# Staging order in four stages of a graph-attention and expert kernel

## The chip, the cores and the metric

The kernel runs on one core of one Trainium2 chip. The metric is the device time of one execution in microseconds (us); the median of three timed executions of the kernel before is 927.75 us (925.98 to 928.05).

## The reference, cut to what matters

1250 nodes with 512 features go through a graph attention layer and then through a transformer layer whose feed-forward part is a mixture of eight experts that all run. 20000 edges, sorted by target, join the nodes.

```python
for h in range(8):                                  # graph attention, on the layernorm of x
    Wx = xn @ Ws[h] + Wb[h]
    s = leaky_relu(Wx[dst] @ a_w[h, :64] + Wx[src] @ a_w[h, 64:] + a_b[h], 0.2)
    alpha = segment_softmax(s, dst)
    outs.append(segment_sum(alpha[:, None] * Wx[src], dst))
x = x + concat(outs)
hx = layernorm(x) * ln_g + ln_b                     # transformer layer
q, k, v = heads(hx @ Wq), heads(hx @ Wk), heads(hx @ Wv)
q, k = l2norm(q) * 8 * qn_g, l2norm(k) * 8 * kn_g
y = softmax(causal(q @ k.T / 8)) @ v  ->  @ Wo
gate = softmax(y @ gate_W + gate_b)
out = x + sum_e gate[:, e] * (gelu(y @ W1[e] + b1[e]) @ W2[e] + b2[e])
```

## The kernel before, in words

Nodes are padded to 1280 and held as ten tiles of 128. The edges make 156 full tiles of 128 and a tail of 32; thirteen tiles make a group, so there are twelve groups and the tail, thirteen units in all. The program is a sequence of stages. Each is one block of instruction lists, one list for each engine, written out by hand; an engine works its list in order, and the lists meet at semaphores. Between two stages all engines meet at a barrier.

**project_nodes** (0 to 88 us in the trace). For each of the ten tiles TensorE transposes the normed tile (L505) and multiplies it by the weights, each split in a high and a low part (L520, L523). ScalarE copies the product to one of two row buffers (`projected_row`, L369; from tile 2 on it first waits until the store of the row buffer's tile before has landed), splits the next tile (`HT_hi`, L359) and norms another (L354). VectorE multiplies the row by the attention vectors (L453), makes the next tile's low part (`HT_lo`, L442) and sums the products to scores (L458); ScalarE appends the scores to the row and SyncE stores it in the source table in HBM. In the middle of its list VectorE runs `flag_windows`: it finds whether any edge's target lies outside its group's window of 128 nodes (L248 to L254), waits for GpSimd to reduce that over the partitions (L329), and works out the groups' bases and the targets relative to them (L256 to L271). At the end VectorE reduces the scores' range and writes the terms of the window table. GpSimd gathers the first eight tiles of rows (L154, into `G_ahead`) once every row is stored.

**sum_edges** (88 to 298 us). GpSimd gathers the source rows of each edge tile by an indirect DMA (L154), one unit after the other, into four sets of buffers. For each unit VectorE makes two one-hot matrices of the targets: `onehot_T` (L834, node by edge, bf16) from a row of targets, and `onehot` (L838, edge by node, fp32, three tiles to an instruction) by an is_equal of a row 0..127 with the relative targets. TensorE looks up the window's terms (L931) and, from those, VectorE and ScalarE form the exponential weights (L857 to L860, then Exp at L909), VectorE weighs the gathered rows (L867), and TensorE sums them by target with `onehot` (L941). `early` of a unit stands one unit ahead in VectorE's list. The results are added to a table in HBM, and read back as `S`.

**project_heads** (298.5 to 431.6 us). For each tile t: the attention sum is scaled, x1 = x + sum (L1107), statistics (L1109, L1111), root on ScalarE (L1034), norm (L1116); TensorE transposes (L1193), ScalarE applies the affine part (L1041) and the high part (L1045), VectorE the low part (L1121); TensorE projects to V, Q, K in this order (L1209, 36 matmuls per tile, three groups of twelve); ScalarE copies V (L1049) and squares Q and K (L1052); VectorE sums the squares (L1127), ScalarE takes the root (L1056), VectorE inverts (L1130) and scales to unit length (L1133); TensorE transposes the heads (L1220) and VectorE stores Q and K transposed (L1143). `prepare` and `norm` of tile t+2 stand in the turn of tile t; `scale` and `store` of tile t-1 as well, and TensorE transposes the heads of t-1 after all of tile t. Before its loop VectorE makes the three low parts of the weights (L1161). GpSimd scales the sums of tiles 2 and up (L1008) and keeps x1 (L1012).

**attend** (431.6 to 645 us). Per head three chunks of queries (512, 512 and 256 columns), 24 slots in all. Before the softmax the row maxima are wanted, so scores are made twice: `score` (L1543, with the mask at L1546) in pieces for VectorE to take maxima (L1463), two slots ahead; `turn_maxima` (L1552) transposes the maxima, and VectorE writes them as extra rows of the operand (L1449); `keys` (L1562, L1563) makes the scores again, transposed and less the maxima, ScalarE takes the exponentials (L1427), GpSimd masks, and `values` (L1578) multiplies them by V, one slot later. A slot runs over its key tiles kt; in each step the order is keys, the turn of the next slot's maxima at one step, pieces of scores, values of the slot before. At the stage's start ScalarE copies Q once and K twice for head 0 in whole rows of 1280 (L1417 to L1419), VectorE makes the low parts (L1440, L1501), and the first scores follow.

After that combine_heads and run_experts (from about 645 us, the experts from 690 us) follow; the change does not touch them.

## Time and profile before

| what | value |
|---|---|
| median of the timed executions | 927.75 us (925.98 to 928.05, 3 executions) |
| the profiled execution, its own time | 924.97 us |
| its span, first to last instruction | 923.2 us, mean granted TensorE clock 0.922 |
| TensorE matmul (PE) busy | 787.6 us, 85% of the span, 4089 instructions |
| TensorE weight load (PEld) busy | 631.5 us, 68% |
| VectorE (DVE) busy | 509.0 us, 55% |
| GpSimd (POOL) busy | 357.2 us, 39% |
| ScalarE (ACT) busy | 263.7 us, 29% |

The line of TensorE's busy tenths over 40 equal slices of 23.1 us is the quickest way to see the stages:

```
PE   4860799798796588995899999997899999999998
DVE  5780787787785646666745556655425333222233
ACT  3320000000000433343344344443433122333221
POOL 1004777777772012102554554420204134442242
PEclk9985788889899779997799999999899999999999
DMA  8415899888985200001000000001203011101003
```

Slices 0 to 3 are project_nodes, 4 to 12 sum_edges, 13 to 18 project_heads, 19 to 27 attend, the rest combine_heads and the experts. A 9 means that the engine is busy in 90% or more of the slice. A time in front of a row is the start of the instruction from the span's start.

### The profile page before, as it was taken

Reading aid. Unit: us, or ns where it says so; the run is one execution under the profiler, and the core shown is the slowest. Engines: PE = TensorE matmul, PEld = TensorE weight load, DVE = VectorE, ACT = ScalarE, POOL = GpSimd, SP = SyncE. Lnnn points to the kernel's source line nnn. Section 1 sums busy time; section 2 is a strip of 40 time slices with the busy share of each in tenths; the row PEclk is TensorE's granted clock in tenths of the full one; section 3 lists DMA queues with packets and bytes.
Section 4 is the critical chain, followed back from the end, with each engine's and each line's share of the span. In section 5 each row is a group of like instructions: output and inputs, shape, how many; then the busy total and the mean of one; then the engine's idle time right before and its main releaser. Section 6 shows DMA issues by size and latency. Waiting matters only on the chain. (4 is left out here: it accounts for less than half of the span.)

```text
span 923.2 us, 12062 instructions
## 1 busy us (share of the span) xinstructions
PE 787.6 (85%) x4089; PEld 631.5 (68%) x4089; DVE 509.0 (55%) x949; ACT 263.7 (29%) x521; POOL 357.2 (39%) x364
## 2 busy tenths in 40 slices
PE   4860799798796588995899999997899999999998
PEld 3640577677685366784577777775787888888886
DVE  5780787787785646666745556655425333222233
ACT  3320000000000433343344444443433122333221
POOL 1004777777772012102554554420204134442242
PEclk9985788889899779997799999999899999999999
DMA  8415899888985200001000000001203011101003
GB/s 187 176 62 140 249 290 284 289 289 257 308 241 170 92 1 1 0 1 45 1 1 16 16 16 6 10 16 30 93 0 94 1 47 47 40 6 45 0 1 111
DMA packets 53057, 84.83 MB, mean 92 GB/s; under 512 B 22875, under 2 KB 26971, under 8 KB 53008
## 3 DMA queue, kind: packets, MB, share of 16 engines
q0 software_dynamic: 12512, 41.61, 14.9%
q1 hardware_dynamic: 35102, 38.56, 12.9%
q10 hardware_dynamic: 5394, 4.03, 1.5%
q8 instruction: 27, 0.44, 0.2%
q14 instruction: 22, 0.18, 0.1%
HBM read 72.32 MB, written 11.87 MB: 91 GB/s over the span
## 5 line engine op out<-in xcount | busy, mean ns | idle before, releaser
L1927 DVE SCALAR_TENSOR_TENSOR X<-psum,gates,X 128x512 f32<-128x512 f32 x80 | 60.1, 751 | 145.5 <-PE psum L1959 145.5
L154 POOL DMA_INDIRECT G<-source_table,sources x109 | 110.8, 1016 | 41.4 <-issue 39.5
L941 PE MATMUL psum<-G,onehot 128*128 128x260 f32 x468 | 116.3, 412 | 9.7 <-DVE G L867 9.7
L941 PEld LDWEIGHTS psum<-G,onehot 128*128 128x128 f32 x468 | 95.2, 206 | 28.2 <-DVE G L867 12.1
L1846 POOL TENSOR_TENSOR hid_lo<-hid,hid_hi 128x1024 fp32r<-128x1024 f32 (+1 forms) x24 | 48.4, 2029 | 134.9 <-ACT hid_hi L1879 134.9
L1562 PE MATMUL psum<-Qs,K_hi 128*128 128x256 f32 (+3 forms) x176 | 88.8, 508 | 3.0 <-ACT PT L1427 2.7
L1463 DVE TENSOR_REDUCE part_max<-psum 128x1 f32<-128x512 f32 (+1 forms) x112 | 60.8, 579 | 38.2 <-PE psum L1543 33.0
L1578 PE MATMUL psum<-w_stage,Vs 128*128 128x512 f32 (+1 forms) x192 | 73.8, 481 | 0.1
L1876 ACT ACTIVATE hid<-psum,b_col 128x512 f32<-128x512 f32 (+1 forms) x48 | 29.5, 614 | 147.5 <-PE psum L1946 134.2
L867 DVE TENSOR_TENSOR G<-G 128x512 f32<-128x512 f32 x109 | 68.1, 690 | 0.9 <-ACT G L909 0.9
L1427 ACT ACTIVATE w_stage<-psum 128x512 f32<-128x512 f32 (+1 forms) x96 | 43.7, 471 | 57.2 <-PE psum L1563 56.9
L1543 PE MATMUL psum<-K_hi,Qs 128*128 128x512 f32 (+2 forms) x144 | 49.6, 398 | 8.2 <-ACT K_hi L1419 4.9
L1563 PE MATMUL psum<-queries_maxima,K_lo 128*128 128x256 f32 (+3 forms) x176 | 55.5, 321 | 0.0
L931 PE MATMUL psum<-window_rows,onehot_T 128*128 128x16 bf16 (+1 forms) x471 | 14.0, 171 | 43.7 <-DVE onehot_T L834 43.7
L1368 POOL TENSOR_SCALAR_AFFINE_SELECT PT<-PT 128x128 f32<-128x128 f32 x48 | 14.2, 306 | 91.5 <-ACT PT L1427 90.3
L1562 PEld LDWEIGHTS psum<-Qs,K_hi 128*128 128x128 f32 x176 | 34.1, 194 | 22.3 <-ACT w_stage L1427 7.0
L941 PE MATMUL psum<-s_then_sums_then_results,onehot 128*128 128x260 f32 (+1 forms) x160 | 42.1, 428 | 4.7 <-DVE s_then_sums_then_results L867 4.7
L931 PEld LDWEIGHTS psum<-window_rows,onehot_T 128*128 128x128 bf16 (+1 forms) x471 | 13.3, 97 | 47.2 <-issue 31.6
L1578 PE MATMUL psum<-PT,Vs 128*128 128x256 f32 (+3 forms) x160 | 45.1, 398 | 0.0
L909 ACT ACTIVATE G<-shifted 128x56 f32<-128x56 f32 (+4 forms) x19 | 4.6, 244 | 140.8 <-DVE shifted L860 140.8
L1563 PEld LDWEIGHTS psum<-queries_maxima,K_lo 128*128 128x128 f32 x176 | 34.2, 194 | 15.3 <-issue 11.5
L1427 ACT ACTIVATE PT<-psum 128x256 f32<-128x256 f32 (+1 forms) x80 | 30.8, 394 | 47.4 <-PE psum L1563 47.4
(265 smaller groups left out, 1713.2 us busy)
## 6 DMA issues: line engine op xcount, KB each, us to landing
w_stage<-in_L_ffn_W_dram SPq DMA_DIRECT2D x16, 512.0 KB, 4.7
targets_row<-target_table SPq DMA_DIRECT2D x12, 416.0 KB, 7.7
held<-sums SPq DMA_DIRECT2D x13, 260.0 KB
sums<-flush SPq DMA_DIRECT2D x13, 260.0 KB, 4.1
source_table<-row SPq DMA_DIRECT2D x10, 260.0 KB, 2.1
sums<-zeros ACTq DMA_DIRECT2D x1, 2600.0 KB, 9.7
QT<-inverse_row SPq DMA_DIRECT2D x7, 320.0 KB, 3.6
out_dram<-X SPq DMA_DIRECT2D x4, 512.0 KB
```

The costliest lines, as they stand in the source:

```text
L154: nc.gpsimd.indirect_dma_start(G[0:ne, t, :], None, source_table, bass.IndirectOffsetOnAxis(ap=sources[0:ne, n:n + 1], axis=0)).then_inc(g ...
L867: nc.vector.tensor_tensor(by_head(G[u % SETS]), by_head(rows_of(u, k)), G[u % SETS][0:ne, t, D:ROW].rearrange("p (h o) -> p h o", o=1).bro ...
L941: last = nc.tensor.matmul(psN[b][i], onehot[o][0:ne, t, :], G[b][0:ne, t, i * HALF:(i + 1) * HALF], start=(t == 0), stop=(t == nt - 1))
L1427: nc.scalar.activation(PT[s % 2][kt][:, lo:hi], psK[n % 2][:, lo:hi], ACT.Exp).then_inc(weighed, 1)
L1463: nc.vector.tensor_reduce(to, region[s % REGIONS][:, 0:k1 - k0], X_AXIS, ALU.max, negate=True).then_inc(maxed, 1)
L1543: last = nc.tensor.matmul(region[s % REGIONS][:, a - k0:e - k0], Q[b][:, i * P:(i + 1) * P], K_hi[b][:, a:e], start=True, stop=not diagonal)
L1562: nc.tensor.matmul(out[:, lo:hi], K_hi[b][:, kt * P:(kt + 1) * P], Q[b][:, columns], start=True, stop=False)
L1563: nc.tensor.matmul(out[:, lo:hi], K_lo[b][:, kt * P:(kt + 1) * P], QM[b][:, columns], start=False, stop=True).then_inc(keyed, 1)
L1578: last = nc.tensor.matmul(psO[s % 2][:, lo:hi], Vs[h % 2][:, kt, :], PT[s % 2][kt][:, lo:hi], start=(kt == 0), stop=(kt == KEYS[c] - 1))
L1846: nc.gpsimd.tensor_tensor(hid_lo[:, :, n0:n1], hid[s][:, :, 0:n1 - n0], hid_hi[:, :, n0:n1].bitcast(F32), ALU.subtract).then_inc(hid_lo_re ...
L1876: nc.scalar.activation(hid[s][:, f, 0:n1 - n0], psH[(FC * s + f) % NB][:, 0:n1 - n0], ACT.Gelu_apprx_tanh, bias=b1_col[:, bass.ds(FC * e + ...
L1927: nc.vector.scalar_tensor_tensor(X[:, t, :], psE[t % NO][:, :], gates[:, t, bass.ds(e, 1)], X[:, t, :], ALU.mult, ALU.add).then_inc(mixed, 1)
```

## The change

It touches four stages.

- project_nodes: three row buffers instead of two; the scratch `products` moves to a buffer of the next stage (`G[1]`); the half of `flag_windows` behind GpSimd's reduction becomes `place_windows` and goes to the end of VectorE's list. Two pairs of semaphores become one pair.
- sum_edges: `onehot` is made on ScalarE, as Relu(1 - Abs(relative - number)), thirteen Abs of one tile each and two Relu (seven and six tiles) per unit, one unit ahead; VectorE no longer makes it. TensorE waits for it with a semaphore of its own.
- project_heads: the matrices go in the order K, Q, V; the heads of tile t-1 are transposed between Q and V of tile t; `store(t-1)` and then `scale(t)` stand in VectorE's turn of tile t; ScalarE squares before it copies V; in front of the loop VectorE makes the third low weights after `norm(1)`, and scales the sums of tile 2 itself, ahead of `low_part(1)`.
- attend: the first head's copies and low parts are made in two pieces (columns 0 to 511, then the rest), and `K_lo` after the first maxima; within each step the order is keys, values, pieces of scores, and the turn last.

```diff
@@ project_nodes @@
+        ROWS = 3
-        product = sb("products", [P, H, 2 * DH])
+        product = spare.rearrange("p t r -> p (t r)")[:, 0:2 * D].rearrange("p (h d) -> p h d", h=H)
-        row = [sb(f"row{b}", [P, ROW]) for b in range(2)]
+        row = [sb(f"row{b}", [P, ROW]) for b in range(ROWS)]
-            nc.vector.tensor_scalar(outside[:, 1:2], outside[:, 1:2], -1.0, None, ALU.mult).then_inc(outside_ready, 1)
-            dve.wait_ge(outside_reduced, 1)
+            nc.vector.tensor_scalar(outside[:, 1:2], outside[:, 1:2], -1.0, None, ALU.mult).then_inc(extremes_ready, 1)
+
+        def place_windows(dve, step):
+            dve.wait_ge(extremes_reduced, 1)
                     act.wait_ge(projected, t + 1)
-                    if t >= 2:
-                        act.wait_ge(row_stored[t % 2], 16 * (t // 2))
+                    if t >= ROWS:
+                        act.wait_ge(row_stored[t % ROWS], 16 * (t // ROWS))
                 step(nc.vector.tensor_scalar(wide_range[:, :], bound_all[0:1, H:H + 1], RANGE, None, ALU.is_gt))
+                place_windows(dve, step)
...
@@ sum_edges @@
                     dve.wait_ge(loaded[b], 32 * (uses(p, u) + 1))
-                    dve.wait_ge(summed, through(p, u, ONEHOTS))
+                    dve.wait_ge(scored, through(p, u, ONEHOTS))
                     nc.vector.tensor_scalar(onehot_T[o][:, 0:nt * ne], targets_row[b][:, 0:nt * ne], numbers_of(window[b][:, :]),
                                             None, ALU.is_equal).then_inc(onehots_ready, 1)
-                    for t0 in range(0, nt, ONEHOT_TILES):
-                        t1 = min(t0 + ONEHOT_TILES, nt)
-                        nc.vector.tensor_tensor(
-                            onehot[o][0:ne, t0:t1, :],
...
+                def onehots(p, u, k):
+                    o, (_, ne), g, (t0, t1) = u % ONEHOTS, sizes(u), ORDER[u], onehot_tiles(u)[k]
+                    if k == 0:
+                        act.wait_ge(summed, through(p, u, ONEHOTS))
+                    if u == 0 and k == 0:
+                        act.wait_ge(relative_moved, p + 1)
+                    for t in range(t0, t1):
+                        last = nc.scalar.activation(onehot[o][0:ne, t, :], iota_row[0:ne, :], ACT.Abs,
+                                                    bias=relative[0:ne, g * TG + t:g * TG + t + 1], scale=-1.0)
+                    last.then_inc(onehot_steps, 1)
+                    act.wait_ge(onehot_steps, onehot_step(p, u, k) + 1)
+                    nc.scalar.activation(onehot[o][0:ne, t0:t1, :], onehot[o][0:ne, t0:t1, :], ACT.Relu,
+                                         bias=1.0, scale=-1.0).then_inc(onehot_steps, 1)
+
                 def one_pass(p):
+                    for k in range(len(onehot_tiles(0))):
+                        onehots(p, 0, k)
...
                             exponentials(p, u, k)
+                            if u + 1 < GROUPS and k < len(onehot_tiles(u + 1)):
+                                onehots(p, u + 1, k)
...
@@ project_heads, ScalarE @@
                 def results(t, b):
-                    act.wait_ge(projected, 3 * t + 1)
+                    for m in range(2):
+                        act.wait_ge(projected, 3 * t + m + 1)
+                        nc.scalar.activation(square[b][m][:, :], psP[b][m + 1][:, :], ACT.Square).then_inc(squared, 1)
...
-                        if not (first and b == 0):
-                            lengths(t - 1, 1 - b)
                         results(t, b)
+                        lengths(t, b)
+                        values(t, b)
@@ project_heads, VectorE @@
                         if not last:
-                            prepare(t + 2, b)
                             norm(t + 2, b)
                         if not (first and b == 0):
-                            scale(t - 1, 1 - b)
+                            store(t - 1, 1 - b)
+                        scale(t, b)
                         if not last:
                             low_part(t + 2, b)
-                        if not (first and b == 0):
-                            store(t - 1, 1 - b)
...
-                low_weights(0)
+                low_weights(MATRICES[0])
                 low_part(0, 0)
-                low_weights(1)
-                low_weights(2)
+                low_weights(MATRICES[1])
                 prepare(1, 1)
                 norm(1, 1)
-                low_part(1, 1)
+                low_weights(MATRICES[2])
                 dve.wait_ge(sums_loaded[1], 16)
                 invert_sums(*S_PARTS[1])
+                rows_of(2, 0)
+                low_part(1, 1)
...
-                scale(NT - 1, 1)
                 store(NT - 1, 1)
@@ project_heads, TensorE @@
-                    for m in range(3):
+                    for k, m in enumerate(MATRICES):
                         if first and b == 0:
-                            pe.wait_ge(w_lo_ready, m + 1)
-                        if first and b == 0 and m == 2:
+                            pe.wait_ge(w_lo_ready, k + 1)
+                        if k == 2 and first and b == 0:
                             transpose(1, 1)
-                        if not first and m == 2:
+                        elif k == 2:
+                            transpose_heads(t - 1, 1 - b)
+                        if m == 2 and not first:
                             pe.wait_ge(stored, 2 * t - 2)
...
@@ attend, start @@
+        FIRST_COLUMNS = [(0, CQ * P), (CQ * P, NP)]
-                nc.scalar.activation(Q[0][rows, :], QT[rows, 0, :], ACT.Copy).then_inc(first_staged, 1)
-                nc.scalar.activation(K_hi[0][rows, :], KT[rows, 0, :], ACT.Copy).then_inc(first_staged, 1)
-                nc.scalar.activation(K_hi[0][others, :], KT[rows, 0, :], ACT.Copy).then_inc(first_staged, 1)
+                for q0, q1 in FIRST_COLUMNS:
+                    nc.scalar.activation(Q[0][rows, q0:q1], QT[rows, 0, q0:q1], ACT.Copy).then_inc(first_staged, 1)
+                    nc.scalar.activation(K_hi[0][rows, q0:q1], KT[rows, 0, q0:q1], ACT.Copy).then_inc(first_staged, 1)
+                    nc.scalar.activation(K_hi[0][others, q0:q1], KT[rows, 0, q0:q1], ACT.Copy).then_inc(first_staged, 1)
...
+                dve.wait_ge(rows_made, 1)
+                maxima(*SLOTS[0])
+                dve.wait_ge(first_staged, 5)
                 nc.vector.tensor_tensor(K_lo[0][rows, :], KT[rows, 0, :], K_hi[0][rows, :].bitcast(F32),
                                         ALU.subtract).then_inc(k_split, 1)
-                dve.wait_ge(rows_made, 1)
-                maxima(*SLOTS[0])
@@ attend, TensorE's order in a slot @@
                     for kt in range(KEYS[c]):
                         keys(h, c, kt)
+                        for n in spread(n_values, kt, *VALUE_STEPS[c]):
+                            values(s - 1, n)
+                        for n in spread(len(to_score), kt, *PIECE_STEPS[c]):
+                            score(after[0], to_score[n])
                         if kt == TURN_STEP[c] and s + 1 < len(SLOTS):
                             turn_maxima(*SLOTS[s + 1])
-                        for n in spread(len(to_score), kt, *PIECE_STEPS[c]):
-                            score(after[0], to_score[n])
-                        for n in spread(n_values, kt, *VALUE_STEPS[c]):
-                            values(s - 1, n)
```

## Rows read from the trace of the kernel before

**Rows 1.** Windows by stage: bounds, length, PE, PEld, DVE, ACT, POOL busy (x), PEclk, DMA, GB/s.
```profile
0.00:71.16 71.16, 46.48 (x172) 33.06 (x172) 49.72 (x96) 22.65 (x45) 3.52 (x18) 0.92 0.47 140
...
88.00:298.50 210.50, 171.44 (x1099) 142.44 (x1099) 159.12 (x362) 7.60 (x27) 150.33 (x149) 0.87 0.84 262
298.50:431.60 133.10, 104.97 (x480) 85.57 (x480) 80.65 (x144) 49.10 (x104) 14.51 (x18) 0.89 0.06 20
...
460.00:640.00 180.00, 177.34 (x869) 129.38 (x869) 103.22 (x180) 88.06 (x206) 75.63 (x109) 1.00 0.05 14
```

**Rows 2.** Timeline of project_nodes, ACT and DVE: start, us, instruction [idle before <-releaser].
```profile
42.07 0.60 ACT L369 ACTIVATE row<-psum 128x512 f32<-128x512 f32 x1 [2.44 <-DMA source_table<-row]
...
42.70 1.23 DVE L453 TENSOR_TENSOR products<-row,a_row 128x1024 f32<-128x1024 f32 x1 [3.31 <-ACT row L369]
...
46.54 1.23 DVE L453 TENSOR_TENSOR products<-row,a_row 128x1024 f32<-128x1024 f32 x1 [0.76 <-ACT row L369]
...
51.82 0.15 DVE L256 TENSOR_SCALAR bad<-outside_all 128x1 f32<-128x1 f32 x1 [0.55 <-POOL outside_all L329]
...
54.30 1.23 DVE L453 TENSOR_TENSOR products<-row,a_row 128x1024 f32<-128x1024 f32 x1
```

**Rows 3.** Timeline of project_nodes, PE and POOL.
```profile
43.91 0.75 PE L505 MATMUL psum<-ident,Hn 128*128 128x128 f32 x4 [1.25 <-ACT Hn L354]
...
56.31 1.77 PE L520 MATMUL psum<-W_hi,HT_hi 128*128 128x512 f32 x4 [3.61 <-DVE HT_lo L442]
...
71.16 1.30 POOL L154 DMA_INDIRECT G_ahead<-source_table,sources  x1 [2.26 <-DMA source_table<-row]
...
88.09 0.94 POOL L154 DMA_INDIRECT G<-source_table,sources  x1 [6.89 <-issue]
```

**Rows 4.** Groups by line, whole span: xcount | busy, mean ns | idle before, releasers.
```profile
L154 POOL DMA_INDIRECT G<-source_table,sources x109 | 110.8, 1016 | 41.4 <-issue 39.5 <-PE psum L941 1.9
...
L838 DVE TENSOR_TENSOR onehot<-iota_row,relative_targets 128x384 f32<-128x384 f32 (+2 forms) x61 | 26.2, 492 | 0.0
```

**Rows 5.** Timeline of sum_edges, POOL's gathers and the first Exp on ACT.
```profile
98.90 0.26 ACT L909 ACTIVATE G<-shifted 128x64 f32<-128x64 f32 x1 [5.85 <-DVE shifted L860]
...
114.64 0.94 POOL L154 DMA_INDIRECT G<-source_table,sources  x1 [1.94 <-PE psum L941]
...
117.28 1.33 POOL L154 DMA_INDIRECT G<-source_table,sources  x1 [0.30 <-issue]
```

**Rows 6.** Timeline of project_heads, ACT and DVE.
```profile
306.09 1.50 ACT L1041 ACTIVATE qkv_HT<-psum,ln_b_col,ln_g_col 128x128 f32<-128x128 f32 x4 [1.99 <-PE psum L1193]
...
308.89 4.49 DVE L1161 TENSOR_TENSOR Wqkv_lo<-w_stage,Wqkv_hi 128x2048 fp32r<-128x2048 f32 x2
...
323.41 1.46 DVE L1107 TENSOR_TENSOR x<-X,s_then_sums_then_results 128x512 f32<-128x512 f32 x1 [2.37 <-issue]
```

**Rows 7.** Timeline of project_heads, PE.
```profile
327.21 1.11 PE L1193 MATMUL psum<-ident,qkv_Hn 128*128 128x128 f32 x4 [6.72 <-DVE qkv_Hn L1116]
...
350.14 0.65 PE L1193 MATMUL psum<-ident,qkv_Hn 128*128 128x128 f32 x4 [1.76 <-DVE qkv_Hn L1116]
...
353.28 0.79 PE L1220 MATMUL psum<-ident,qk_unit 128*128 128x128 f32 x4 [2.48 <-DVE qk_unit L1133]
...
354.57 2.05 PE L1209 MATMUL psum<-Wqkv_hi,qkv_HT_hi 128*128 128x512 f32 x4
...
406.02 1.18 PE L1209 MATMUL psum<-Wqkv_hi,qkv_HT_hi 128*128 128x512 f32 x4
...
415.09 1.18 PE L1209 MATMUL psum<-Wqkv_hi,qkv_HT_hi 128*128 128x512 f32 x4
...
428.63 1.05 PE L1220 MATMUL psum<-ident,qk_unit 128*128 128x128 f32 x4 [4.20 <-DVE qk_unit L1133]
```

**Rows 8.** Timeline of attend, PE, the first scores.
```profile
435.40 0.47 PE L1543 MATMUL psum<-K_hi,Qs 128*128 128x128 f32 x1 [4.87 <-ACT K_hi L1419]
```

**Rows 9.** Groups by line: the scores of attend, whole span.
```profile
L1543 PE MATMUL psum<-K_hi,Qs 128*128 128x512 f32 (+2 forms) x144 | 49.6, 398 | 8.2 <-ACT K_hi L1419 4.9 <-DVE part_max L1463 3.3
```

130 lines of the change are left out of this document (71 added, 59 removed).

## The prediction

> **What bounds the kernel now.** I read the windows by stage first, because the busy share of the whole span mixes stages with different limits [rows 1]. In project_nodes TensorE is busy for 46.5 of 71.2 us and VectorE for 49.7: neither is full, so the stage is a chain that hands work from engine to engine. In sum_edges TensorE (171 of 210.5) and VectorE (159) look heavy, but GpSimd's 149 gathers with 150 us of busy time are back to back: each has 0.30 us of issue ahead of it [rows 5] and a run of 0.94 to 1.02, and of 41.4 us idle before the gathers into G only 1.9 come from another engine [rows 4]. 149 times 1.25 to 1.3 is 186 to 194 us, most of the stage. In project_heads TensorE works 105 of 133 us, with holes that can be named. In attend it works 177.3 of 180 us at a granted clock of 1.00: full.
>
> The timeline came next, engine by engine, at the places that the diff touches [rows 2, 3, 5 to 8], and the groups by line for prices and totals [rows 4, 9]. The sum goes against the profiled execution's own 924.97 us.
>
> **project_nodes.** Two stalls are touched. First, ScalarE waits 2.44 us at tile 4 until the store of tile 2's row has left the buffer; VectorE then idles 3.31 and TensorE 1.25 [rows 2, 3]. With a third buffer tile 4 needs the store of tile 1, one tile earlier, and the loop's period is 3.84 us (42.70 to 46.54 [rows 2]), so that wait goes. What is late next is TensorE's own products of tile 5, which end at 42.66, 1.25 before 43.91: I count that idle and 0.3 of a slower start behind it, 1.6 us gained, between nothing at the end and 2.44.
>
> Second, `flag_windows` holds VectorE in the middle: from 46.54 to 54.30 is 7.76 us for a turn that otherwise takes 3.84 [rows 2]. The half that moves runs from 51.27 (0.55 of waiting for GpSimd ahead of 51.82) to 54.30: 3.0 us. The first half, 1.74 us, stays, and 0.76 of it fits in the idle that a turn has anyway. Gain 3.0. TensorE, idle 3.61, started the next products at 1.77 us for four matmuls [rows 3], against 1.18 when it had not waited (as in [rows 7], same shape); with a shorter hole I count 0.6 back. Sum **5.2**, between 3.0 (the row wait doesn't reach the end, no clock gain) and 6.4 (2.44 and 3.92).
>
> The path to the stage's end is: last row stored, then GpSimd's first gather ahead at 71.16, which had waited 2.26 for that store. All of it moves up. The moved ten instructions (2.45 us without their wait) now stand behind the window terms at VectorE's end; they cost nothing, because GpSimd's eight gathers ahead take 10 us from 71.16 and the barrier comes after them (its next gather starts at 88.09 [rows 3]). Without that cover they would cost 2.45.
>
> **sum_edges.** VectorE loses L838's 61 instructions, 26.2 us [rows 4]; but it is not the bound, and what its relief can give is only what reaches the gathers. Those in G have a mean of 1016 ns against 0.94 us for an undisturbed one (114.64 [rows 5]): (1.016 - 0.94) x 109 = 8 us of stretch in all. `onehot` is a block of 26.2/12 = 2.2 us per unit; the gather that starts inside one takes 1.33, so 0.39 more [rows 5]. Once for each of twelve units that is 4.7 us; by L838's share of VectorE's busy time in the stage, 26.2 of 159, it would be 1.3. I take 2.6, between the two, and keep 0 and 4.7 as ends.
>
> The Trainium skill, in "SBUF — State Buffer", section "Who interferes with whom", says that a VectorE instruction with two SBUF inputs contends with a GpSimd instruction that reads SBUF, and that the loser is blocked, not throttled, for the whole instruction. Here the neighbour of a 2.2 us block lost 0.39 us, so the trace bears out the contention, not a block of that length.
>
> ScalarE gains 13 Abs and 2 Relu per unit. Four 128x128 activations take 1.50 us, 0.375 each [rows 6]; a Relu over 896 elements scales from 0.60 us for 512 [rows 2] to 1.05, over 768 to 0.9. A unit is 4.9 + 1.95 = 6.8 us, with its Exps and waits under 8, against 13 x 1.25 = 16.3 us of gathers: hidden, since ScalarE is busy 7.6 of 210 us now [rows 1]. It is not hidden at the first unit. ScalarE is free from 93.05 (5.85 before 98.90 [rows 5]) and now makes all of unit 0's one-hots ahead of the first Exp: 93.05 + 6.8 + 0.2 for two waits = 100.0, or 99.2 if an Abs takes 0.3, against 98.90. So the first sums are 0.3 to 1.3 late, and they release the one gather that waits for TensorE, 1.94 at 114.64 [rows 5]: I add 0.9. Sum: 2.6 - 0.9 = **1.7** gained, from 4.4 gained (4.7 less 0.3) to 1.3 lost.
>
> **project_heads.** Four terms, replayed on the rows.
> - Tile 1's projection waits for tile 2's norm: TensorE idles 6.72 before 327.21 [rows 7]. Before the change two low weights (4.49 us) stand ahead of `prepare(1)`, and x1 of tile 2 waits 2.37 for GpSimd to scale it, then takes 1.46 beside it [rows 6]. After, one low weight (2.25) stands ahead and one behind `norm(1)`, and VectorE scales tile 2 itself (0.69) ahead of `low_part(1)`. That puts the norm of tile 2 at about 322.5 instead of 327.2: 4.7 gained; the remaining hole is about 2.
> - The idles of 1.76 and 2.48 (350.14, 353.28 [rows 7]) are the norm of tile 4, behind GpSimd's scaling, and the heads of tile 2, which TensorE took at once. Between Q and V the heads of the tile before have had half a tile of time: 4.2 gained. The slow start after it (2.05 us for four matmuls at 354.57 against 1.18 at 406.02) I leave in.
> - From 354.57 to 415.09 are six tiles, 60.5 us. TensorE alone takes 9.07 for the tile at 406.02, which has no transposes of a next tile, and 0.57 more with them: 5 x 9.64 + 9.07 = 57.3. Gained 3.2, if the other engines keep up: VectorE's 80.65 us [rows 1] less three low weights are 7.4 busy per tile, about 9 with the short waits between its steps.
> - The tail, 415.09 to 431.3, is 16.2 us with a wait of 4.20 [rows 7]. With K and Q first, their twelve groups of matmuls end at 5.5 of 9.1, and the scaling runs beside V: Q 5.5, square 0.6, the stores of the tile before to 7.5, sums 1.3, root and inverse 0.7, scaling 1.3, transposes and two stores 2.5 is 13.8. Gained 2.4.
>
> Sum **14.6**. Lower bound 9: half the first term, no gain in the period. Upper 17: all of the first idle.
>
> **attend.** At its start TensorE waits 4.87 for ScalarE's three copies in whole rows [rows 8]; halves come after 40% of the columns, but the next in line are VectorE's two low parts, which then set the first maxima: **0.5** gained (0.8 to -0.3). In the steps no work is added, only its order within a step of some 1.3 us differs. There are 2.7 us of idle in 180 [rows 1], so it can't give more than that; pieces of scores wait 3.3 us for VectorE in the whole stage [rows 9], and later pieces and a later turn could cost as much again. The turn moves back by the pieces and values of one step, under 1.3 us, and its maxima are two slots ahead. I take 0.1 lost.
>
> Sum: 5.2 + 1.7 + 14.6 + 0.4 = 21.9; 924.97 - 21.9 = 903.1. The median before lies 2.8 above its profiled execution; with the same offset the forecast is **905.9**.
>
> **Rivals.**
> - *The new turn in project_heads is too long.* Store and then scale stand in one turn; if each short wait grows, the period stays at the present 60.5/6 = 10.1 us and half of the first term goes. Then 9.0 instead of 14.6: 911.5. For it: VectorE's turn (about 9) and TensorE's period are less than 1 us apart. Against: of the waits that make the present 10.1, the scale that stands behind the next tile's norm is what the new order takes out.
> - *ScalarE becomes the bound of sum_edges* (the other side). It decides when 13 Abs and 2.4 us of Relus and Exps exceed the 16.3 us of a unit's gathers, so from 1.07 us per Abs; slower than before from 1.21 (1.83 more in each of twelve units), and at 1.4 us a unit takes 20.6, 4.3 more, times twelve 52 us: 958. Against: 0.375 for the same shape [rows 6]; a semaphore wait stands at only two of fifteen instructions. The Trainium skill, in "ScalarE: Activation LUTs", section "Rules for kernel authors", has relu-like work on VectorE, not ScalarE; by rows too the move is dear (6.8 us for 2.16), and it only pays because ScalarE idles.
> - *Values ahead of scores starve VectorE.* Maxima come late, and each slot begins with a wait; at 0.5 us for each of 24 slots +12: 917.9. Against: the wait in front of maxima is VectorE's, and the maxima are needed two slots later.
> - *The gathers' stretch goes wholly.* If it is the one-hots that cause it, 8 instead of 2.6: 900.5. Against: it is seen beside other VectorE work too.
> - *The attention's new order does nothing*, as TensorE is full: that is in the forecast, a cost of 0.1.
>
> **How the numbers follow.** The forecast, each part within its bounds, 0.63; project_heads smaller 0.17; late maxima 0.07; whole stretch 0.10; ScalarE the bound 0.03. For the range, the distances from the forecast's terms to their bad ends are 2.2, 3.0, 5.6, 0.8 and 3.2, to the good ends 1.2, 2.7, 2.4, 0.3 and 2.8; together, as independent, 7.5 and 4.8. With the offset of the median in doubt by 2.8 and the first rivals inside, 897 to 916. Less than 0.2% (1.9 us) can't be told from no change. 20 of the 21.9 us must fail before faster is lost: 0.95; same 0.02; slower 0.03.
>
> **What would show it.** project_nodes: no wait on DMA at L369, no 3.6 us hole of TensorE, first gather ahead near 66. sum_edges: last gather some 7 earlier than now, of which 1.7 are its own; an Abs of 0.3 to 0.4. project_heads: 118.5 us instead of 133.1, projections every 9.6, a last wait on heads below 2. attend: PE at 177 of 180. It would be wrong if an Abs took over 1 us, if project_heads kept a hole in every tile, or if TensorE's busy share in attend fell below 0.95.

## The result

The changed kernel takes 897.97 us (median of 5 executions, 895.35 to 899.68) against 927.71 us before (five executions by now): a ratio of 0.9686, 95% interval 0.9666 to 0.9706, so 29.1 us less (27.3 to 31.0). A second series of the same kernel gave 896.77 us, ratio 0.9676 (0.9656 to 0.9695). The forecast was 905.9, in a range of 897 to 916: the sign held and the size was short by 7.9 us. The range held by luck: 897.97 lies 1 us inside its lower end and the 896.77 of the second series 0.2 outside. The profiled execution took 897.97 us, with a span of 896.2 and a mean granted clock of 0.938 (0.922 before).

Where it came from is read stage by stage. I take five marks from each trace: GpSimd's first gather of sum_edges, ScalarE's first weights in project_heads, ScalarE's first copy in attend, its first copy after attend, and the end. Twelve other profiles (the changed kernel again and eleven experiments, below) give each stage several times with and without its change, and so show how far a stage differs by itself.

| stage, up to its mark | without its change: mean (profiles, lowest to highest) | with it | difference | forecast |
|---|---|---|---|---|
| project_nodes and the gathers ahead | 87.9 (8, 87.2 to 88.6) | 81.8 (5, 81.2 to 82.4) | -6.0 | -5.2 |
| sum_edges | 210.3 (7, 208.8 to 211.3) | 206.1 (4, 205.5 to 207.2) | -4.2 | -1.7 |
| project_heads | 132.7 (7, 131.9 to 133.3) | 114.4 (5, 114.3 to 114.4) | -18.3 | -14.6 |
| attend, start and order | 215.2 (9, 214.0 to 216.3) | 215.3 (3, 214.8 to 216.2) | +0.1 | -0.4 |
| sum | | | -28.4 | -21.9 |

(The profiles that change only a part of a stage are in neither column.) The combination of heads and the experts, which the change doesn't touch, took 277.6 us in the profile before and 278.6 after; over all profiles it lies between 277 and 281, so a difference of 1 us there says nothing. The offset of 2.8 us between median and profile before, which I carried over, was not there after: both are 897.97. That accounts for 2.8 of the missing 7.9. The other 5.1 are the stages: the two profiles differ by 27.0 us, where 21.9 were forecast. By the means of the table the stages missed 6.5, because the profile before was a quick execution.

The windows by stage, after (bounds, length, then PE, PEld, DVE, ACT, POOL busy with counts, granted clock, DMA share, GB/s):

```profile
0.00:64.20 64.20, 42.40 (x172) 30.29 (x172) 47.45 (x85) 22.28 (x45) 4.38 (x17) 0.98 0.52 155
...
81.10:288.38 207.28, 166.36 (x1099) 138.45 (x1099) 134.59 (x301) 75.31 (x210) 144.81 (x149) 0.90 0.84 266
288.38:402.50 114.12, 99.79 (x480) 81.59 (x480) 81.03 (x145) 48.64 (x104) 13.80 (x17) 0.93 0.07 23
...
431.00:611.00 180.00, 176.95 (x878) 128.21 (x877) 109.99 (x182) 88.99 (x208) 85.01 (x112) 1.00 0.06 14
```

Against [rows 1]: TensorE's work is the same, 480 matmuls in project_heads, but they take 99.8 us instead of 105.0, at a clock of 0.93 instead of 0.89. That is a first hint of what the forecast left out, the slow matmuls behind a wait. In sum_edges VectorE lost 24.5 us of work and ScalarE gained 67.7, and the stage is 3.2 us shorter in this pair of profiles. In attend TensorE was full before and still is.

project_nodes, the timeline after (start, us, instruction [idle before <-releaser]), at the places of [rows 2, 3]:

```profile
38.51 0.58 ACT L370 ACTIVATE row<-psum 128x512 f32<-128x512 f32 x1
...
39.12 1.23 DVE L454 TENSOR_TENSOR s_then_sums_then_results<-row,a_row 128x1024 f32<-128x1024 f32 x1 [0.76 <-ACT row L370]
...
42.96 1.23 DVE L454 TENSOR_TENSOR s_then_sums_then_results<-row,a_row 128x1024 f32<-128x1024 f32 x1 [0.76 <-ACT row L370]
...
47.63 1.23 DVE L454 TENSOR_TENSOR s_then_sums_then_results<-row,a_row 128x1024 f32<-128x1024 f32 x1
...
49.63 1.19 PE L522 MATMUL psum<-W_hi,HT_hi 128*128 128x512 f32 x4 [0.41 <-DVE HT_lo L443]
...
64.20 1.30 POOL L154 DMA_INDIRECT G_ahead<-source_table,sources  x1 [2.17 <-DMA source_table<-row]
```

The wait on DMA at the row copy is gone. The turn with the first half of `flag_windows` in it takes 47.63 - 42.96 = 4.67 us instead of 7.76, and TensorE's hole in front of the next products is 0.41 instead of 3.61.

sum_edges: two groups by line of after, two rows of ScalarE and GpSimd's one wait for TensorE, at the places of [rows 4, 5]:

```profile
L154 POOL DMA_INDIRECT G<-source_table,sources x109 | 106.0, 973 | 43.5 <-issue 39.5 <-PE psum L969 4.0
...
L923 ACT ACTIVATE onehot<-iota_row,relative_targets 128x128 f32<-128x128 f32 x157 | 48.2, 386 | 0.0
```

```profile
86.51 2.15 ACT L923 ACTIVATE onehot<-iota_row,relative_targets 128x128 f32<-128x128 f32 x7
...
92.18 0.24 ACT L913 ACTIVATE G<-shifted 128x64 f32<-128x64 f32 x1
...
108.61 0.94 POOL L154 DMA_INDIRECT G<-source_table,sources  x1 [4.00 <-PE psum L969]
```

A gather into G takes 973 ns instead of 1016. Seven Abs take 2.15 us, 0.31 each. The first Exp starts 92.18 - 81.21 = 10.97 us after the stage's first gather, against 98.90 - 88.09 = 10.81 before.

project_heads, TensorE, after, at the places of [rows 7]:

```profile
311.80 0.66 PE L1231 MATMUL psum<-ident,qkv_Hn 128*128 128x128 f32 x4 [1.41 <-DVE qkv_Hn L1152]
312.21 1.19 PE L1249 MATMUL psum<-Wqkv_hi,qkv_HT_hi 128*128 128x512 f32 x4
...
332.06 0.66 PE L1231 MATMUL psum<-ident,qkv_Hn 128*128 128x128 f32 x4 [0.88 <-DVE qkv_Hn L1152]
332.48 1.19 PE L1249 MATMUL psum<-Wqkv_hi,qkv_HT_hi 128*128 128x512 f32 x4
...
389.60 1.07 PE L1249 MATMUL psum<-Wqkv_hi,qkv_HT_hi 128*128 128x512 f32 x4
...
400.29 0.66 PE L1260 MATMUL psum<-ident,qk_unit 128*128 128x128 f32 x4 [1.47 <-DVE qk_unit L1169]
```

The waits of 6.72, 1.76 and 4.20 are now 1.41, 0.88 and 1.47, and the one of 2.48 is gone. Behind 1.41 and 0.88 the first four matmuls of the projection take 1.19 us. Before, behind 6.72, they took 2.06, and 2.05 behind 2.48 [rows 7]:

```profile
327.98 2.06 PE L1209 MATMUL psum<-Wqkv_hi,qkv_HT_hi 128*128 128x512 f32 x4
```

attend, TensorE at the stage's start, after:

```profile
404.55 0.48 PE L1583 MATMUL psum<-K_hi,Qs 128*128 128x128 f32 x1 [3.17 <-ACT K_hi L1459]
...
406.72 0.79 PE L1583 MATMUL psum<-K_hi,Qs 128*128 128x512 f32 x1 [0.55 <-DVE neg_max L1500]
...
420.10 0.80 PE L1583 MATMUL psum<-K_hi,Qs 128*128 128x512 f32 x1 [3.13 <-DVE part_max L1500]
```

The first score starts 1.9 us after the first copy (402.69), against 3.8 before (435.40 less 431.63 [rows 8]); but by the last of these rows the gain is gone: 17.41 us after the first copy, against 17.37 before (449.00):

```profile
449.00 0.62 PE L1543 MATMUL psum<-K_hi,Qs 128*128 128x512 f32 x1 [2.88 <-DVE part_max L1463]
```

### The profile page after: what moved, and what is told of

Read it like the earlier page. It is cut to its first block and busy times, and to the rows that moved or that the text cites. A ratio compares the mean times of both kernels' runs of the same rounds, so it can differ in the third digit from the quotient of the medians.

```text
span 896.2 us, 12251 instructions
## 1 busy us (share of the span) xinstructions
PE 774.5 (86%) x4089; PEld 620.1 (69%) x4089; DVE 491.6 (55%) x890; ACT 331.2 (37%) x706; POOL 361.2 (40%) x363
## 5 line engine op out<-in xcount | busy, mean ns | idle before, releaser
L154 POOL DMA_INDIRECT G<-source_table,sources x109 | 106.0, 973 | 43.5 <-issue 39.5
L969 PEld LDWEIGHTS psum<-G,onehot 128*128 128x128 f32 x468 | 96.3, 208 | 29.4 <-DVE G L871 13.1
L1602 PE MATMUL psum<-Qs,K_hi 128*128 128x256 f32 (+3 forms) x176 | 75.6, 433 | 3.0 <-ACT PT L1467 2.7
L1583 PE MATMUL psum<-K_hi,Qs 128*128 128x512 f32 (+2 forms) x144 | 66.0, 517 | 8.5 <-DVE part_max L1500 4.7
L1407 POOL TENSOR_SCALAR_AFFINE_SELECT PT<-PT 128x128 f32<-128x128 f32 x48 | 18.4, 398 | 87.0 <-ACT PT L1467 86.4
L923 ACT ACTIVATE onehot<-iota_row,relative_targets 128x128 f32<-128x128 f32 x157 | 48.2, 386 | 0.0
L1583 PEld LDWEIGHTS psum<-K_hi,Qs 128*128 128x128 f32 x144 | 29.7, 207 | 23.6 <-DVE part_max L1500 11.2
L154 POOL DMA_INDIRECT s_then_sums_then_results<-source_table,sources x40 | 38.8, 969 | 12.2 <-issue 12.2
```

The lines of the kernel that those rows point to most:

```text
L154: nc.gpsimd.indirect_dma_start(G[0:ne, t, :], None, source_table, bass.IndirectOffsetOnAxis(ap=sources[0:ne, n:n + 1], axis=0)).then_inc(g ...
L969: last = nc.tensor.matmul(psN[b][i], onehot[o][0:ne, t, :], G[b][0:ne, t, i * HALF:(i + 1) * HALF], start=(t == 0), stop=(t == nt - 1))
L1583: last = nc.tensor.matmul(region[s % REGIONS][:, a - k0:e - k0], Q[b][:, i * P:(i + 1) * P], K_hi[b][:, a:e], start=True, stop=not diagonal)
L1602: nc.tensor.matmul(out[:, lo:hi], K_hi[b][:, kt * P:(kt + 1) * P], Q[b][:, columns], start=True, stop=False)
```

## The experiments

**Each stage alone.** Four kernels, each the kernel before with one stage function of the changed one.

```diff
 e1_nodes:  project_nodes as changed, the rest as before
 e2_edges:  sum_edges as changed, the rest as before
 e3_heads:  project_heads as changed, the rest as before
 e4_attend: attend as changed, the rest as before
```

> The kernel before with project_nodes alone changed (third row buffer, second half of flag_windows last). The prediction's step says 5.2 us less than before. The trace of after says 6.9 (first gather ahead at 64.20 instead of 71.16), of which 0.7 is there before the first changed instruction matters. Theory: 6.2 to 6.9 less, in this stage alone. Rival: the gain is handed back at the gathers of the next stage, under 4 less.

> The kernel before with sum_edges alone changed (one-hots on ScalarE). The prediction's step says 1.7 less. The trace of after says 3.2 less from the stage's first gather to the next stage, with gathers of a mean 973 ns instead of 1016. Theory: 3.2 less, the gathers' stretch. Rival 1, ScalarE's extra work shows: 0 to 1 less. Rival 2, the stretch goes whole: 5 less.

> The kernel before with project_heads alone changed. The prediction's step says 14.6 less, the trace of after 18.8. Theory: 18.8, since the holes that are left are too short for the granted clock to fall, so no projection starts slowly. Rival: part of the 18.8 came from the stages ahead (TensorE's state at the entry), 14 to 16 here.

> The kernel before with attend alone changed (first head's copies in two pieces, values ahead of scores, turn last). The prediction's step says 0.4 less. The trace of after says 0.96 more from attend's first copy to the next stage's. Theory: 0 to 1 more. Rival: the 0.96 is a difference between executions, 0 to 0.5 less.

| kernel | median, us | ratio to before, interval | from the ratio, us | its stage |
|---|---|---|---|---|
| e1_nodes | 922.73 | 0.9958 (0.9943 to 0.9973) | -3.9 (2.5 to 5.3 less) | 82.4 |
| e2_edges | 922.26 | 0.9959 (0.9942 to 0.9976) | -3.8 (2.2 to 5.4 less) | 205.5 |
| e3_heads | 908.57 | 0.9804 (0.9781 to 0.9828) | -18.2 (15.9 to 20.3 less) | 114.4 |
| e4_attend | 926.13 | 0.9995 (0.9978 to 1.0011) | -0.5 (2.0 less to 1.0 more) | 216.2 |

The four add up to -26.4 us, with an uncertainty of some 3; the whole gave -29.1. Within that uncertainty the stages don't depend on one another, and project_heads' 18 us are its own: the rival that its speed came from the stages ahead falls. e2_edges agrees with its theory, but its interval does not exclude the 5 us of a stretch that goes whole, and for e4_attend theory and rival can't be told apart. e1_nodes missed its expectation of 6.2 to 6.9: its stage is 5.5 us shorter than the mean without the change, while the whole gained 2.5 to 5.3, where its rival has it. But the gain is not handed back at the gathers, as that rival says: its sum_edges took 209.2 us, less than the mean of 210.3. Its profile has 280.6 us behind attend, the longest of all; that the gain is handed back there was not tested.

**What project_nodes gains by which half.** e6_place moves the late half of `flag_windows` but keeps two buffers.

```diff
-        ROWS = 3
+        ROWS = 2        # in the changed project_nodes, the rest as before
```

> The kernel before with project_nodes of the changed kernel, but two row buffers instead of three: the late half of flag_windows alone is moved. Theory: with all of the stage's change the first gather ahead came some 5 us sooner; this alone gives 3 of it and the wait of 2.4 us at the third store stays. Rival: without the third buffer the wait for the store grows by what the move gives, under 1.5 less.

Measured: 923.06 us, ratio 0.9952 (0.9934 to 0.9970). ScalarE's row copy and VectorE's turns in its timeline:

```profile
41.31 0.60 ACT L370 ACTIVATE row<-psum 128x512 f32<-128x512 f32 x1 [2.41 <-DMA source_table<-row]
...
45.78 1.22 DVE L454 TENSOR_TENSOR s_then_sums_then_results<-row,a_row 128x1024 f32<-128x1024 f32 x1 [0.76 <-ACT row L370]
...
50.44 1.23 DVE L454 TENSOR_TENSOR s_then_sums_then_results<-row,a_row 128x1024 f32<-128x1024 f32 x1
...
67.14 1.30 POOL L154 DMA_INDIRECT G_ahead<-source_table,sources  x1 [2.28 <-DMA source_table<-row]
```

From the row copy at 41.31 to the first gather are 25.83 us; before it was 71.16 - 42.07 = 29.09, in the changed kernel 64.20 - 38.51 = 25.69. So the move is worth 3.3 to 3.4, near the 3.0 forecast, and the wait for the store is untouched by it: the rival, that it grows, falls. What the third buffer gives lies ahead of the row copy: from the third tile's row copy to this one were 42.07 - 31.58 = 10.49 us, and after it is 38.51 - 30.84 = 7.67, 2.8 less. All nine profiles with two buffers have 10.46 to 10.50 there, and all five with three have 7.67 or 7.68. The timed kernels can't tell e6 from e1 (their intervals overlap almost wholly).

**What stretches the gathers.** e7_relief takes 40 of VectorE's 61 one-hot instructions away without giving them to another engine: the last eight of the thirteen units are summed with stale one-hots, so its sums are not those of the reference and only its time is of use.

```diff
-                    for t0 in range(0, nt, ONEHOT_TILES):
+                    for t0 in range(0, nt if u <= 4 else 0, ONEHOT_TILES):
```

> The kernel before, in which VectorE makes the edge-by-node one-hots for the first five units only; the last eight units use stale ones, so 40 of L838's 61 instructions are left out and nothing is added on ScalarE. Theory: the gathers are stretched by VectorE's one-hots; with two thirds of them gone the mean of the gathers into G falls from 1016 to about 985 ns and the stage is 3 to 4 us shorter. Rival: the gain of sum_edges comes from elsewhere (the order of early, the wait for scored): 0 to 1 less.

Measured: 924.75 us, ratio 0.9977 (0.9962 to 0.9991), 0.8 to 3.5 us less; the stage took 207.35. Groups by line:

```profile
L154 POOL DMA_INDIRECT G<-source_table,sources x109 | 108.6, 996 | 41.4 <-issue 39.6 <-PE psum L941 1.8
```

The mean of 996 ns is 20 below the kernel before, where I had expected 31, but that alone shows little: e5_fill (below), with all of VectorE's one-hots, has the same.

```profile
L154 POOL DMA_INDIRECT G<-source_table,sources x109 | 108.5, 996 | 41.4 <-issue 39.5 <-PE psum L941 1.8
```

All 149 gathers of the stage together say more. They are busy for 148.6 to 150.8 us in the seven profiles with the old sum_edges (mean 150.0), for 147.5 in e7_relief, and for 144.8 to 146.1 in the four with the new one (mean 145.4). In the seven, the 28 to 33 gathers that overlap an instruction of L838 have a mean of 1.11 to 1.19 us, and the others 0.96 to 0.97. The stage of e7_relief is 2.9 us under the mean of 210.3 and 1.5 under the lowest of the seven. Two thirds of the instructions are gone; for all of them that makes 4.4 by the stage and, from the 2.5 that the gathers lost, 3.9 by the gathers. So VectorE's one-hots do slow the gathers, and relief alone is enough for the stage's gain of 4.2. The size is known only roughly, as the timed interval reaches down to 0.8, and that ScalarE's order or the changed wait of `early` adds something is not excluded. The Trainium skill, in "SBUF — State Buffer", section "Who interferes with whom", names a mechanism for it (two SBUF inputs of VectorE against a GpSimd instruction that reads SBUF). No run here singles that mechanism out; the traces show the slowing. A block of one-hots is five instructions of up to 0.56 us, and the 0.39 us that the gather beside one lost is less than one of them: the prediction measured this loss against the block of 2.2 us, and it speaks neither for nor against being held up for one instruction.

**What ScalarE's new work costs.** e11_triple is e2_edges with two more Abs for each.

```diff
+                    for i in range(2 * (t1 - t0)):
+                        nc.scalar.activation(idle_onehot[0:ne, i, :], iota_row[0:ne, :], ACT.Abs,
+                                             bias=relative[0:ne, g * TG + t0:g * TG + t0 + 1], scale=-1.0)
                     for t in range(t0, t1):
```

> The kernel before with the changed sum_edges, and for each Abs two more of the same size into a buffer that nothing reads: ScalarE's work per unit rises from some 6.3 us by 8.0 to 14.3, still under the 16.3 of a unit's gathers. Theory (ScalarE is hidden but for the first unit): only the first unit's 8.0 us show, in GpSimd's one wait for TensorE; sum_edges takes 214 instead of 206, about 4 us more than the kernel before in all. Rival 1 (ScalarE is the bound, or its order behind the Exps holds the weights up): 8 us in each of twelve units, up to 96 more. Rival 2: nothing shows, since the first wait has room: 206.

Measured: 931.12 us, ratio 1.0057 (1.0039 to 1.0074); the stage took 216.5, 10.4 more than with one Abs. GpSimd's timeline, and the groups by line:

```profile
121.96 0.94 POOL L154 DMA_INDIRECT G<-source_table,sources  x1 [10.15 <-PE psum L971]
```

```profile
L154 POOL DMA_INDIRECT G<-source_table,sources x109 | 107.6, 987 | 49.7 <-issue 39.3 <-PE psum L971 10.5
...
L922 ACT ACTIVATE idle_onehot<-iota_row,relative_targets 128x128 f32<-128x128 f32 x314 | 94.1, 386 | 0.0
```

Two Abs for each of 157 came with it: 94 us of ScalarE's time. What shows of them is the first unit's 26, 8 us: GpSimd's wait, 1.60 us in e2_edges, is 10.15. ScalarE is hidden at three times the Abs; the rival in which it becomes the bound falls, though its first unit is on the path. The other 2 us or so are the gathers' own time, 148.0 us together instead of 145.9 in e2_edges; why they are longer is not shown.

**The slow start of TensorE in project_heads.** Two kernels. e5_fill leaves the kernel before as it is and fills the wait of 6.7 us with matmuls:

```diff
                         project(t, b, first)
+                        if first and b == 0:
+                            for i in range(26):
+                                nc.tensor.matmul(bank[7][:, :], HT_hi[0][:, i % KC, :], W_hi[0][:, i % KC, :], start=True, stop=True)
                         if not last:
                             transpose(t + 2, b)
```

> The kernel before, with 26 matmuls of 128x512 added in TensorE's wait after tile 0's projection in project_heads (their result is not used). Nothing else moves. Theory: the wait of 6.7 us is what lets the granted clock fall, so that tile 1's first matmuls took 2.06, 1.91 and 1.85 us for four instead of 1.2 and 1.1; with the wait filled tile 1 runs at full speed and the stage is about 2.4 us shorter. Rival: the slow start has another cause, or the time is taken again by tile 2's and 4's waits: 0. A second rival: the added matmuls delay tile 2's transposes, 0.5 to 1 more.

Measured: 923.86 us, ratio 0.9967 (0.9950 to 0.9984), 1.5 to 4.6 us less; the stage took 130.3 instead of 132.7. TensorE in e5_fill:

```profile
318.60 6.05 PE L1229 MATMUL psum<-Wqkv_hi,qkv_HT_hi 128*128 128x512 f32 x26
325.63 0.66 PE L1193 MATMUL psum<-ident,qkv_Hn 128*128 128x128 f32 x4 [0.98 <-DVE qkv_Hn L1116]
326.04 1.19 PE L1209 MATMUL psum<-Wqkv_hi,qkv_HT_hi 128*128 128x512 f32 x4
```

Two windows of the kernel before, the wait and tile 1's first products, and then the same two of e5_fill (columns as above; the granted clock is the third number from the end):

```profile
320.50:327.20 6.70, 0.00 (x0) 0.00 (x0) 3.55 (x9) 1.11 (x3) 2.04 (x2) 0.68 0.00 0
328.00:332.90 4.90, 4.90 (x14) 3.84 (x13) 2.03 (x4) 2.13 (x5) 0.00 (x0) 0.50 0.02 3
```

```profile
318.60:325.40 6.80, 6.05 (x27) 4.69 (x25) 3.56 (x9) 0.89 (x3) 2.04 (x2) 1.00 0.00 0
326.00:330.90 4.90, 4.90 (x24) 4.06 (x23) 2.07 (x4) 2.40 (x6) 0.00 (x0) 1.00 0.02 3
```

In 4.9 us TensorE ends 14 matmuls at a clock of 0.50 (1.2 GHz), and 24 at 1.00 (2.4 GHz). No result of the added matmuls is used, no engine waits for them, and the kernel is faster: the price of the wait was 6.7 us, and then another 2.4.

e12_front goes the other way: the changed project_heads with its old front.

```diff
                 low_weights(MATRICES[1])
+                low_weights(MATRICES[2])
                 prepare(1, 1)
                 norm(1, 1)
-                low_weights(MATRICES[2])
+                low_part(1, 1)
                 dve.wait_ge(sums_loaded[1], 16)
                 invert_sums(*S_PARTS[1])
-                rows_of(2, 0)
-                low_part(1, 1)
... (and GpSimd scales the sums of tile 2 again)
```

> The kernel before with project_heads changed, but its front left as it was: the third low weights ahead of tile 1's preparation, tile 2's sums scaled by GpSimd. Order of the matrices, heads between Q and V, and VectorE's turns are the new ones. The whole of project_heads' change takes the stage from 132.7 to 114.4 us. Theory: TensorE's wait before tile 2's transposes comes back, and it costs twice, once as a wait of 5 to 6 us and once more as a slow start of tile 1 of 2 to 2.5: the stage takes 121 to 123. Rival 1, the wait alone: 119 to 120. Rival 2, the new loop takes the wait up later: 115 to 117.

Measured: 916.88 us, ratio 0.9891 (0.9869 to 0.9914), some 8 us of e3_heads' 18 lost; the stage took 121.6. TensorE in e12_front:

```profile
328.47 1.12 PE L1199 MATMUL psum<-ident,qkv_Hn 128*128 128x128 f32 x4 [6.74 <-DVE qkv_Hn L1123]
329.24 2.06 PE L1217 MATMUL psum<-Wqkv_hi,qkv_HT_hi 128*128 128x512 f32 x4
331.09 1.91 PE L1217 MATMUL psum<-Wqkv_lo,qkv_HT_hi 128*128 128x512 f32 x4
...
340.93 1.17 PE L1217 MATMUL psum<-Wqkv_hi,qkv_HT_hi 128*128 128x512 f32 x4
```

Tile 1 starts 29.56 us into the stage instead of 23.83, and takes 11.69 to tile 2's start instead of 9.60: 5.7 for the wait and 2.1 for the slow start. The new front is worth 7 of the 18, the new order of the loop the other 11; how these divide among the order of the matrices, the place of the heads and VectorE's turns was not tested.

**The order in attend.** e9_order is the changed kernel with the old order in each step; the changed kernel ran beside it.

```diff
                         keys(h, c, kt)
-                        for n in spread(n_values, kt, *VALUE_STEPS[c]):
-                            values(s - 1, n)
+                        if kt == TURN_STEP[c] and s + 1 < len(SLOTS):
+                            turn_maxima(*SLOTS[s + 1])
                         for n in spread(len(to_score), kt, *PIECE_STEPS[c]):
                             score(after[0], to_score[n])
-                        if kt == TURN_STEP[c] and s + 1 < len(SLOTS):
-                            turn_maxima(*SLOTS[s + 1])
+                        for n in spread(n_values, kt, *VALUE_STEPS[c]):
+                            values(s - 1, n)
```

> The changed kernel as it is, beside the next two on one chip: 0.966 to 0.971 of before.

> The changed kernel with the old order in each step of attend (turn, pieces of scores, values); everything else as changed. Theory: TensorE is busy 177 of 180 us either way, so the order gives nothing: within 0.8 us of the changed kernel. Rival 1: values ahead of scores cost, 1 to 2 less here. Rival 2: they gain, 1 to 2 more here.

Measured: 896.77 us for the changed kernel, ratio 0.9676 (0.9656 to 0.9695), and 897.94 for e9_order, 0.9697 (0.9671 to 0.9723). The medians are 1.2 us apart, which is where the rival that values ahead gain has it, but the intervals overlap, and attend took 214.81 and 214.80 us in the two profiles. The order in attend's steps does nothing that can be measured here.

**A faster version.** e10_better makes two more moves that the trace of after suggested.

```diff
 sum_edges, ScalarE
-                    for k in range(len(onehot_tiles(0))):
-                        onehots(p, 0, k)
+                    onehots(p, 0, 0)
                     for u in range(GROUPS):
                         for k in range(len(parts(u))):
                             exponentials(p, u, k)
+                            if u == 0 and k == 0:
+                                onehots(p, 0, 1)
 attend, VectorE
                 for k, (q0, q1) in enumerate(FIRST_COLUMNS):
+                    if k == 0:
+                        nc.vector.memset(QM[1][second, :].bitcast(F32), 0.0)
+                    else:
+                        nc.vector.memset(K_lo[1][second, :].bitcast(F32), 0.0).then_inc(others_cleared, 1)
... (and these two memsets leave clear_second)
```

> The changed kernel with two more moves: the first Exp of sum_edges stands ahead of the second half of unit 0's one-hots, and two of the three memsets of head 1's buffers in attend stand in VectorE's waits at the stage's start instead of ahead of the third slot's maxima. Theory: the first sums start 1.7 sooner and GpSimd's one wait for TensorE falls from 4.0 to 2.3; TensorE's wait of 3.1 at the third slot's scores falls to about 0.9: 3.5 to 4 less than the changed kernel. Rival: the waits only move, to the weights of unit 0's second part and to the first maxima: within 1.

Measured: 892.67 us, ratio 0.9629 (0.9612 to 0.9647), 4.1 us under the changed kernel beside it (0.9676). Rows of its timeline, GpSimd and TensorE:

```profile
107.07 0.94 POOL L154 DMA_INDIRECT G<-source_table,sources  x1 [1.20 <-PE psum L970]
```

```profile
416.25 0.50 PE L1587 MATMUL psum<-K_hi,Qs 128*128 128x512 f32 x1 [0.71 <-DVE part_max L1501]
```

sum_edges took 204.4 us, 1.4 under the two others of that series, and attend 210.6, 4.2 under them. For attend that is more than the wait that was removed (3.36 in the changed kernel beside it, 0.71 here, 2.65 less). The rest goes with the granted clock. From 20 to 30 us after the stage's first copy it is 1.00 here, and 0.79 in the changed kernel (0.70 to 0.95 in all thirteen other profiles):

```profile
420.60:430.60 10.00, 9.61 (x51) 6.56 (x50) 6.18 (x11) 5.69 (x13) 5.98 (x7) 1.00 0.00 0
```

```profile
422.69:432.69 10.00, 9.61 (x42) 6.95 (x42) 4.85 (x10) 4.49 (x10) 6.92 (x8) 0.79 0.00 0
```

That fits the slow start once more: TensorE is busy for 9.61 us in both, and ends 51 matmuls (of several sizes) instead of 42. No run separates it from the two moves.

## Why the forecast was right, and where it was not

- **Bounds by stage.** Right in kind: chains in project_nodes and project_heads, gathers in sum_edges, TensorE in attend. All of the gain came from the three stages named, and nothing was lost in the untouched ones.
- **project_nodes, 5.2 forecast, 6.0 measured.** The moved half gave 3.3, forecast 3.0. The term that failed is the row wait: 1.6 forecast, 2.8 measured, more even than the 2.44 that I had set as its upper end (0.17 of the rest is a wait for the store before, at 35.69; 0.2 is not placed). I had capped it at TensorE's idle of 1.25 [rows 3], as if TensorE's products came next. They don't. That idle is short only where TensorE had started slowly near 30 us (1.25 and 1.09 in two profiles); in the other seven with two buffers it is 2.1 to 2.2, as in e2_edges. And e1_nodes, which has that slow start and three buffers, copies its rows every 3.85 us all the same. One row of e2_edges, then three of e1_nodes:

```profile
43.16 0.75 PE L505 MATMUL psum<-ident,Hn 128*128 128x128 f32 x4 [2.14 <-ACT Hn L354]
```

```profile
30.72 2.08 PE L522 MATMUL psum<-W_hi,HT_hi 128*128 128x512 f32 x4
...
35.77 0.58 ACT L370 ACTIVATE row<-psum 128x512 f32<-128x512 f32 x1
...
39.62 0.58 ACT L370 ACTIVATE row<-psum 128x512 f32<-128x512 f32 x1
```

  The 0.6 for the clock did not show as a gain of its own. That the ten moved instructions cost nothing held (they run from 64.42 to 66.87, while the gathers go on to 74.3).
- **sum_edges, 1.7 forecast, 4.2 measured.** The cost of the first unit, 0.9 forecast, hardly shows: the first Exp comes 10.64 to 11.11 us after the first gather in four profiles, against 10.15 to 11.81 in the seven without the change, and GpSimd's one wait is 4.00, 3.01, 1.71 and 1.60, against 1.57 to 2.36. An Abs takes 0.31 us instead of the 0.375 assumed (and my terms give a delay of 0.3 to 1.1, not 1.3). The term that failed is the stretch: 2.6 forecast, and all gathers together are 4.6 shorter. My upper end, 0.39 for each of twelve units, was the better value; by share of busy time I had assumed that all of VectorE's work stretches alike. The sum lies inside the stated ends (4.4 gained to 1.3 lost).
- **project_heads, 14.6 forecast, 18.3 measured, outside the stated upper end of 17.** Each place was right. What failed is the price of the first wait: the sum takes its length alone and puts the slow matmuls behind it at nothing, without a reason. In the pair of profiles: up to tile 1's start 5.7 (forecast 4.7), tile 1 to tile 3 6.3 (4.2), tile 3 to tile 9 3.4 (3.2), the tail 3.5 (2.4). The second term holds the slow start of tile 1, 2.4 (11.96 to 9.60 us), which the shorter wait took with it; e5_fill and e12_front show that this part belongs to the wait. The one slow start that the prediction names and leaves in, at 354.57, went as well, but its 1.1 us were already in the third term, which counts six tiles at full speed. In the tail 13.8 was a wrong sum: its terms give 13.3, and 13.1 was measured; and the old tail reached to ScalarE's first copy of the next stage, 16.5 instead of 16.2.
- **attend, 0.4 forecast, nothing measured.** The start gained 1.9 at the first score and 0.8 at the first maxima, and lost it again: `K_lo` now stands between the first maxima and the next, so VectorE begins the second slot's maxima 8.06 us after the first copy (410.75) against 8.03 before (439.66). VectorE after, then before:

```profile
408.52 1.48 DVE L1543 TENSOR_TENSOR K_lo<-KT,K_hi 64x1280 fp32r<-64x1280 f32 x1
...
410.75 4.43 DVE L1500 TENSOR_REDUCE part_max<-psum 128x1 f32<-128x512 f32 x8
```

```profile
439.66 4.43 DVE L1463 TENSOR_REDUCE part_max<-psum 128x1 f32<-128x512 f32 x8
```

  The step that failed is the 0.5: I followed the first maxima and not the second. The order in the steps cost nothing that shows, as forecast.
- **The rivals.** "project_heads too long a turn" falls (a period of 9.5 us). "ScalarE the bound" falls by e11_triple. "Values starve VectorE" falls by e9_order. "The stretch goes wholly" falls too: 149 gathers at 0.94 us are 140.1, so the stretch of all of them was some 10 us (150.0 less 140.1), and 4.6 of it went.

## What to carry to other kernels

A wait of TensorE is to be priced twice: its own length, and the slow matmuls behind it where the granted clock fell; here a wait that went from 6.7 us to 1.4 gained both, and one dummy run of matmuls in the wait showed how much the second part is. Moving elementwise work to an idle engine can pay even where the engine that loses it isn't the bound, if it slows a third one (here GpSimd's gathers); a run that only takes the work away shows it, read over several profiles, as one profile's mean gather differs by 20 ns without any change. And in attend, where TensorE is full, the order of its instructions gave nothing, while the waits at the stage's start were worth 4 us.

## What the runs showed of the hardware

- TensorE after a wait of 6.7 us ran at a granted clock of 0.50 for the next 4.9 us, fourteen matmuls against twenty-four; after waits of 0.98 and 1.41 us in project_heads it ran at full speed. One wait was followed by either: the 1.61 us in front of 29.34 in project_nodes, which the change doesn't touch, had four matmuls of 2.08 us behind it in four of the fourteen profiles (the one before among them) and of 1.19 or 1.20 in ten. So a single profile's price for such a place can be a microsecond off by chance, as TensorE's idle in project_nodes was, 1.25 in one profile and 2.14 in another.
- An Abs of 128x128 on ScalarE with a pointer as bias has a mean of 386 ns and follows its neighbour every 0.31 us. The Trainium skill, in "ScalarE: Activation LUTs", section "What ACT_TABLE_LOAD costs", gives 280 ns and 0.833 ns per element for it, which is 387: the trace agrees.
- The same stage without any change differs by up to 2.5 us between executions (sum_edges 208.8 to 211.3), project_heads by only 0.1 once its long waits are gone (114.3 to 114.4), against 1.4 with them (131.9 to 133.3).
